# All stages of a three-stage decoder layer in one block, with the quantised linears' weights stored turned

### What does this kernel compute?

```
# 1. attention with low-rank query and key/value, 16 heads, rotary part, causal softmax
q = rmsnorm(x @ q_a.T) @ q_b.T;  kv = rmsnorm(ckv) @ kv_b.T
probs = softmax(mask(q . k * SCALE));  x = layernorm(x + (probs @ v) @ o.T)

# 2. two SmoothQuant linears with silu between
def _smooth_quant_linear(x, w):            # x [T, D], w [O, D]
    amax_x = max(abs(x), axis=0);  amax_w = max(abs(w), axis=0)
    s = sqrt(max(amax_x, EPS) / max(amax_w, EPS))
    xs = x / s;  ws = w * s
    x_scale = max(max(abs(xs), axis=-1), EPS) / 127
    w_scale = max(max(abs(ws), axis=-1), EPS) / 127
    x_q = clip(round(xs / x_scale));  w_q = clip(round(ws / w_scale))
    return x_q @ w_q.T * x_scale * w_scale.T
h = _smooth_quant_linear(x, guw);  gate, up = split(h, 2)
x = layernorm(x + _smooth_quant_linear(silu(gate) * up, dw))

# 3. eight dense gated experts, each weighted per token by a router
weights = golden_weights(sigmoid(x @ Wr / temperature))       # top-2 fallback
x = layernorm(x + sum_e weights[e] * ((silu(x @ Wg[e]) * (x @ Wu[e])) @ Wd[e]))
```

### Which lines change?

- Attention, quantised linears and experts become programs that run one after the other on each engine inside one block; semaphores now order what the block's end ordered.
- The probabilities of head 0 are scaled by VectorE and those of head 1 by ScalarE; GpSimd scales from head 2 on.
- The two quantised weights come from the host transposed, with their input columns on partitions. Column maxima are then reductions along a row and need no turning in attention. The factor s is a value for each partition: VectorE and ScalarE multiply by it, TensorE turns the scaled weights into PSUM banks, VectorE takes the row maxima there, ScalarE rounds from there, and TensorE turns them again for the product.
- GpSimd now rounds two token tiles of the first linear and makes three of the four gated products, and no longer makes low parts of expert 1's weights, which VectorE makes inside the expert stage.
- The logits and their turned copy lie in the banks of expert 1, so that only expert 1's first down product waits for them, and the routing steps come one block later.

```diff
-TOP_SLOTS = (TOP_SLOT + KD, TOP_SLOT + KD + KI)
...
-    if j in TOP_SLOTS:
-        steps.append(("tops", TOP_SLOTS.index(j)))
...
+                        if (j, rest[0]) == (1, (0, 1)):
+                            act.wait_ge(inv_ready, 2)
+                            act.wait_ge(probs_ready, 1)
+                            for q in range(QB):
+                                row = probs_at(1, q, 0, SEEN[q])
+                                last = nc.scalar.activation(row, row, ACT.Copy, scale=row_inv[:, 1, q:q + 1])
+                            last.then_inc(probs_ready, 1)
...
-                at = slice(k * P, (k + 1) * P)
+                w, ready = ((g.w1, g.w1_in), (g.w2, g.w2_in))[i]
                 dve.wait_ge(ready, 16)
-                nc.vector.tensor_reduce(out[:, at], w[:, :, at].rearrange("p t k -> p k t"), AX_X, ALU.max,
-                                        apply_absolute_value=True).then_inc(top_part, 1)
+                nc.vector.tensor_reduce(g.w_tops[:, n:n + 1], w[:, k, :], AX_X, ALU.max,
+                                        apply_absolute_value=True).then_inc(g.w_tops_ready, 1)
...
+                            dve.wait_ge(inv_ready, 1)
+                            for q in range(QB):
+                                row = probs_at(0, q, 0, SEEN[q])
+                                last = nc.vector.tensor_scalar(row, row, row_inv[:, 0, q:q + 1], None, ALU.mult)
+                            last.then_inc(probs_ready, 1)
...
+            NORMALISED_ELSEWHERE = 2
...
-                normalise(j)
+                if j >= NORMALISED_ELSEWHERE:
+                    normalise(j)
...
+        z_bank, w_bank = g.bank[4:8], (g.bank[4:8], [g.bank[k] for k in (4, 5, 6, 7)])
+        inverse_bank, step_bank = (g.bank[0], g.bank[5]), (g.bank[4], g.bank[2])
...
+            sp.wait_ge(g.front_mm, len(USES))
...
-                pe.wait_ge(factor_ready, 2 * i + 1)
-                spread(nc, scale_bank, factor[:, 1], g.ident, n).then_inc(spread_mm, 1)
+                keep_busy(nc, g, z_bank[3], 8 if i == 0 else 5)
                 pe.wait_ge(factor_ready, 2 * i + 2)
-                spread(nc, inverse_bank, factor[:, 0], g.ident, n).then_inc(spread_mm, 1)
-                keep_busy(nc, g, g.bank[7], 16 if i == 0 else 6)
-                def turn_tokens(half):
-                    for t in range(2 * half, 2 * half + 2):
-                        if half:
-                            pe.wait_ge(back_rounded, t - 1)
-                        else:
-                            pe.wait_ge(x_rounded, 2 * i + t + 1)
-                        for k in range(n):
-                            last = nc.tensor.transpose(x_bank[t][:, k * P:(k + 1) * P], hidden[:, t, k * P:(k + 1) * P],
-                                                       g.ident[:])
-                        last.then_inc(x_turned, 1)
...
+                spread(nc, inverse_bank[i], factor[:, 0], g.ident, n).then_inc(spread_mm, 1)
+                for k in range(n):
+                    if k < VECTOR_CHUNKS[i]:
+                        pe.wait_ge(z_dve, sum(VECTOR_CHUNKS[:i]) + k + 1)
+                    else:
+                        pe.wait_ge(z_act, i * (KD - VECTOR_CHUNKS[0]) + k - VECTOR_CHUNKS[i] + 1)
+                    for t in range(KD):
+                        last = nc.tensor.transpose(z_rows(i, t)[:, k * P:(k + 1) * P], w[:, k, t * P:(t + 1) * P], g.ident[:])
+                        if k == n - 1:
+                            last.then_inc(z_mm, 1)
+                keep_busy(nc, g, x_bank[1 if i == 0 else 3], 12 if i == 0 else 5)
...
+                    pe.wait_ge(w_rounded, KD * i + (t + 1 if i == 0 or t < 2 else 2 * (t // 2 + 1)))
+                    if i and t == 1:
+                        pe.wait_ge(inverse_read, 2)
+                    for k in range(n):
+                        last = nc.tensor.transpose(w_bank[i][t][:, k * P:(k + 1) * P], w_round[:, t, k * P:(k + 1) * P],
...
-                act.wait_ge(spread_mm, 2 * i + 1)
-                nc.scalar.activation(w_row[:, 0:width], scale_bank[:, 0:width], ACT.Copy).then_inc(row_copied, 1)
+                act.wait_ge(factor_ready, 2 * i + 1)
+                for k in range(VECTOR_CHUNKS[i], n):
+                    nc.scalar.activation(w[:, k, :], w[:, k, :], ACT.Copy, scale=factor[:, 1, k:k + 1]).then_inc(z_act, 1)
                 if i == 0:
                     act.wait_ge(inverse_read, 1)
-                    nc.scalar.activation(inverse_row[:], inverse_bank[:], ACT.Copy).then_inc(inverse_copied, 1)
-                for f in range(2 * i, 2 * i + 2):
-                    act.wait_ge(g.gate_up_in[1][f], 16)
-                    for kind in range(2):
-                        nc.scalar.activation(g.gate_up_hi[1][:, f, kind], g.gate_up_raw[1][:, f, kind],
-                                             ACT.Copy).then_inc(early_hi, 1)
-                for t in range(2):
-                    act.wait_ge(x_per, 2 * i + 1)
-                    row = hidden[:, t, 0:width]
-                    nc.scalar.activation(row, row, ACT.Copy, bias=ROUND, scale=per[:, 0, t:t + 1]).then_inc(x_rounded, 1)
-                for t in range(2, KD):
+                    nc.scalar.activation(inverse_row[:], inverse_bank[0][:], ACT.Copy).then_inc(inverse_copied, 1)
+                    round_ahead(range(2))
+                for t in range(KD):
                     act.wait_ge(w_per, i + 1)
-                    row = w[:, t, 0:width]
-                    nc.scalar.activation(row, row, ACT.Copy, bias=ROUND, scale=per[:, 1, t:t + 1]).then_inc(w_rounded_act, 1)
-                def lower_tokens(half):
-                    for t in range(2 * half, 2 * half + 2):
-                        act.wait_ge(x_turned, rows_before(i) + t + 1)
+                    nc.scalar.activation(w_round[:, t, 0:width], z_rows(i, t), ACT.Copy, bias=ROUND,
+                                         scale=per[:, 1, t:t + 1]).then_inc(w_rounded, 1)
...
+            round_ahead(range(2, KF))
...
-            def gate(t):
-                dve.wait_ge(silu_done, t + 1)
-                nc.vector.tensor_tensor(gated[:, t, :], gated[:, t, :], hidden[:, t, INNER:], ALU.mult).then_inc(gated_ready, 1)
...
+                for k in range(VECTOR_CHUNKS[i]):
+                    nc.vector.tensor_scalar(w[:, k, :], w[:, k, :], factor[:, 1, k:k + 1], None, ALU.mult).then_inc(z_dve, 1)
...
+                for t in range(0, KD, 1 + i):
+                    dve.wait_ge(z_mm, KD * i + t + 1 + i)
+                    rows = z_rows(i, t) if i == 0 else z_bank[2 + t // 2][:].rearrange("p (t k) -> p t k", t=2)
+                    w_max = chain.mark(nc.vector.tensor_reduce(rowmax[:, 1, t:t + 1 + i], rows, AX_X, ALU.max,
+                                                               apply_absolute_value=True))
+                chain.after(w_max)
+                w_step = steps(1, every)
+                chain.after(w_step)
+                inverses(1, every, w_per)
...
+                    last_row = gated[:, QB - 1, :]
+                    for t in range(QB - 1):
+                        column_maxima(1, KI, t)
+                        if t == 0:
+                            dve.wait_ge(silu_done, QB)
+                            nc.vector.tensor_tensor(last_row, last_row, hidden[:, QB - 1, INNER:],
+                                                    ALU.mult).then_inc(gated_dve, 1)
+                    last = column_maxima(1, KI, QB - 1)
...
-            for i, w, n, tiles in LINEARS:
-                pool.wait_ge(row_copied, i + 1)
-                for t in range(KD - 1):
-                    nc.gpsimd.tensor_tensor(w[:, t, :], w[:, t, :], w_row[:, 0:n * P], ALU.mult).then_inc(w_scaled, 1)
-                if i == 0:
-                    pool.wait_ge(inverse_copied, 1)
-                    for t in range(2, QB):
-                        nc.gpsimd.tensor_tensor(hidden[:, t, :], g.res[:, t, :], inverse_row[:], ALU.mult).then_inc(x_scaled, 1)
-                for n in range(4 * i, 4 * i + 4):
-                    f, kind = divmod(n, 2)
-                    pool.wait_ge(early_hi, n + 1)
-                    nc.gpsimd.tensor_tensor(g.gate_up_lo[1][:, f, kind], g.gate_up_raw[1][:, f, kind],
-                                            g.gate_up_hi[1][:, f, kind].bitcast(F32), ALU.subtract).then_inc(g.early_lo, 1)
+                norm.apply(nc, g.res[:, t, :], t).then_inc(g.second_normed, 1)
+        def gpsimd_program(pool):
+            pool.wait_ge(inverse_copied, 1)
+            for t in range(2, QB):
+                nc.gpsimd.tensor_tensor(hidden[:, t, :], g.res[:, t, :], inverse_row[:], ALU.mult).then_inc(x_scaled, 1)
+            pool.wait_ge(x_per, 1)
+            for t in range(2):
+                row = hidden[:, t, :]
+                nc.gpsimd.tensor_scalar(row, row, per[:, 0, t:t + 1], ROUND, ALU.mult, ALU.add).then_inc(x_round_pool, 1)
+            for t in range(QB - 1):
+                pool.wait_ge(silu_done, t + 1)
```

(153 more changed lines are left out.)

193 lines of the change are left out of this document (86 added, 107 removed).

### What did one profiled run look like?

One profiled execution on the slowest core, in us unless ns is written; L12 is line 12 of the kernel. 1 busy time (PEld: TensorE's weight loads), 2 busy tenths in 40 slices (PEclk: granted clock), 3 DMA queues, 4 the chain that ended last, 5 costly groups with the idle time before them and its releaser, 6 DMA issues. The chain is left out here.

```text
span 473.3 us, 6892 instructions; the slowest of 8 cores (456.4 to 473.3 us)
## 1 busy us (share of the span) xinstructions
PE 442.6 (94%) x2463; PEld 379.5 (80%) x2467; DVE 299.5 (63%) x672; ACT 249.4 (53%) x528; POOL 191.7 (40%) x164
## 2 busy tenths in 40 slices
PE   7999879999999999999999976868899999999993
PEld 4888758888888888888888844536799999999993
DVE  4485345556656667655665679884578767666725
ACT  5545554655655746666555316662765544554422
POOL 0162796475875877969565109060000000000000
PEclk9877777888888889999999997979999999999997
DMA  8993012020120211101000029500346446630001
GB/s 212 288 323 140 5 55 61 2 100 18 56 63 0 75 43 57 45 2 55 1 0 1 1 95 329 201 0 23 113 134 222 134 179 222 187 127 0 1 1 44
DMA packets 17265, 42.79 MB, mean 90 GB/s; under 512 B 2128, under 2 KB 4432, under 8 KB 17232
## 3 DMA queue, kind: packets, MB, share of 16 engines
q1 hardware_dynamic: 17232, 42.36, 27.7%
HBM read 41.83 MB, written 0.52 MB: 89 GB/s over the span
## 5 line engine op out<-in xcount | busy, mean ns | idle before, releaser
L903 POOL TENSOR_SCALAR probs<-probs,row_inv 128x128 f32<-128x128 f32 (+1 forms) x64 | 68.3, 1084 | 16.6 <-DVE row_inv L790 15.9
L94 PE MATMUL bank<-xt_hi,gate_up_low 128*128 128x256 f32 x252 | 71.3, 283 | 0.0
L93 PE MATMUL bank<-xt_lo,gate_up_hi 128*128 128x256 f32 x252 | 71.3, 283 | 0.0
L92 PE MATMUL bank<-xt_hi,gate_up_hi 128*128 128x256 f32 x252 | 71.3, 283 | 0.0
L699 ACT ACTIVATE probs<-probs,neg_max 128x256 f32<-128x256 f32 (+1 forms) x64 | 35.8, 560 | 33.4 <-DVE neg_max L781 32.6
L92 PEld LDWEIGHTS bank<-xt_hi,gate_up_hi 128*128 128x128 f32 x252 | 48.2, 191 | 1.3
L93 PEld LDWEIGHTS bank<-xt_lo,gate_up_hi 128*128 128x128 f32 x252 | 48.2, 191 | 1.1
L94 PEld LDWEIGHTS bank<-xt_hi,gate_up_low 128*128 128x128 f32 x252 | 48.2, 191 | 0.0
L796 DVE TENSOR_TENSOR pt_lo<-bank,pt_hi 128x512 fp32r<-128x512 f32 (+1 forms) x64 | 28.5, 485 | 25.6 <-ACT pt_hi L707 25.5
L1456 ACT ACTIVATE silu<-bank 128x256 f32<-128x256 f32 x32 | 12.3, 383 | 56.0 <-PE bank L94 56.0
L781 DVE CUSTOM_DVE_ANT_0 probs<-bank,mask,query_inverse 128x256 f32<-128x256 f32 (+1 forms) x64 | 32.9, 547 | 10.8 <-PE bank L587 10.7
(11 more groups left out here) (293 smaller groups left out, 1247.6 us busy)
## 6 DMA issues: line engine op xcount, KB each, us to landing
gate_up<-in_w_gu SPq DMA_DIRECT2D x32, 512.0 KB, 5.0
down<-in_w_d SPq DMA_DIRECT2D x8, 1024.0 KB, 7.9
vo_w<-in_vo_w SPq DMA_DIRECT2D x8, 640.0 KB, 4.0
qk_w<-in_qk_w SPq DMA_DIRECT2D x8, 512.0 KB, 3.4
rope_w<-in_rope_w SPq DMA_DIRECT2D x8, 192.0 KB, 2.4
x_t<-in_x_t SPq DMA_DIRECT2D x4, 256.0 KB, 6.1
wa<-in_w_a SPq DMA_DIRECT2D x4, 256.0 KB, 6.4
res<-in_x SPq DMA_DIRECT2D x1, 1024.0 KB, 12.6
```

Of the source, the lines that this page charges most:

```text
L92: nc.tensor.matmul(out, w_hi, x_hi, start=start, stop=False)
L93: nc.tensor.matmul(out, w_hi, x_lo, start=False, stop=False)
L94: return nc.tensor.matmul(out, w_lo, x_hi, start=False, stop=stop)
L903: last = nc.gpsimd.tensor_scalar(row, row, row_inv[:, j % 2, q:q + 1], None, ALU.mult)
```

### How fast was the old version?

| | before |
|---|---|
| median of 3 runs | 475.05 us (473.85 to 475.86) |
| profiled execution's own time | 475.29 us |
| its span (slowest core, core 6) | 473.3 us |
| spans of the 8 cores | 456.4 to 473.3 us, granted clock 0.975 to 0.908 |
| busy PE / DVE / ACT / POOL | 442.6 / 299.5 / 249.4 / 191.7 us |
| PE, 60 to 180 us | 116.8 of 120 us busy, granted clock 0.81 |
| PE, 270 to 324 us | 42.4 of 54 us busy, granted clock 0.87 |
| PE, 340 to 456 us | 116.0 of 116 us busy, granted clock 1.00 |

### What was predicted before the run?

It took PE to bound attention and the experts, and the quantised linears to be a chain through all engines. 5 + 2.5 + 2 + 1 + 1.2 = 11.7 us gave about 463.5 us; likeliest 464.5, 8 in 10 between 456 and 471.

### Did it help?

The edit saved 3.7% of the run time.

| | before | after |
|---|---|---|
| median | 475.31 us (473.85 to 475.86, 4 runs) | 458.25 us (458.01 to 458.71, 4 runs) |
| ratio | | 0.9633, 95% interval 0.9591 to 0.9674 |
| span of the profiled execution, slowest core | 473.3 us (core 6) | 456.7 us (core 4) |
| busy PE / DVE / ACT / POOL | 442.6 / 299.5 / 249.4 / 191.7 us | 434.2 / 293.8 / 250.2 / 170.5 us |

The change took 17 us off: 3.6% by the medians, 3.7% by the ratio. Four events that both programs have cut the span into stretches: the aggregate of the first layer norm's statistics (the end of attention), ScalarE's square root for the second layer norm (the end of the quantised linears), its root for the last one, and the end.

The account below looks back on a forecast made before the run.

Parts of the forecast that it names:

- First heads of attention: Attention: PE's 2.0 and 2.5 us waits behind GpSimd's scaling go, with the clock falls behind them; 5 us net.
- The giving back: Attention: ScalarE and VectorE carry the scaling ahead of the next head's rounding, estimated to give back 2 us.
- The 0.5 us promised for the maxima that are no longer turned: Attention: without the turned maxima PE has some 0.5 us less work.
- Quantised linears: Both linears: 2.5 us from the first and 2 us from the second, the latter at half width with shorter gating.
- The step on the first linear: First linear: weight steps about 3 us sooner, maxima from PSUM about 2.48 us, ScalarE rounding four tiles; 2.5 us kept.
- Joins: Between the stages: two block ends vanish, an estimated 1 us in all.
- Experts: Expert stage: PE's 1.7 us wait for the routing goes, less a possible 0.5 us at the start; 1.2 us.
- the 0.5 us feared for VectorE's added low parts: Experts' start: expert 1's low parts, now VectorE's, fit below PE's pace but may cost 0.5 us.
- The lower clock feared in attention: Attention: less idle time may bring a lower granted clock, so the likeliest time was 464.5 us, not 463.5 us.

### Why was the prediction right, and where its sum was short?

The change made the kernel 17 us faster (475.31 to 458.25 us, ratio 0.9633, interval 0.9591 to 0.9674). The prediction said 464.5 us with a range of 456 to 471: the way and the range held, and its sum of 11.7 us was some 5 us short, for one reason above the others: the quantised linears gave 8.2 us where it had 4.5.

**The main cause is work taken off GpSimd at two places, about 9 of the 16.6 us between the two traces: 5.0 us at the first two heads of attention and 4.1 us in the quantised linears.** At the first place PE (TensorE) waited for GpSimd itself; at the second, GpSimd held up VectorE.

- **First heads of attention, predicted 5 us, right.** The step said that PE's waits of 2.0 us (probabilities) and 2.5 us (low weights queued behind their scaling) would go, with the half clock behind them, that ScalarE and VectorE would give 2 us back, and that 0.5 us would come from maxima no longer turned there. The end of attention moved from 276.0 to 270.0 us, 0.6 us of it by the missing block end. With only this scaling put back into the changed kernel the ratio rose from 0.9633 to 0.9738, 5.0 us (2 to 8 us by the intervals), both waits came back (3.4 and 2.7 us), and PE ran at half clock behind each. The giving back is there too: PE waits 2.1 us in slot 1 for a low part, because ScalarE scales head 1 for 1.92 us first. PE's waits for such low parts grew from 0.9 to 3.0 us in all, 2.1 us.

```profile
53.09 1.92 ACT L718 ACTIVATE probs<-probs,row_inv 128x128 f32<-128x128 f32 x4 [0.96 <-DVE row_inv L777]
...
54.91 0.57 ACT L668 ACTIVATE q_hi<-bank 128x512 fp32r<-128x512 f32 x1
...
56.60 0.42 PE L92 MATMUL bank<-pt_hi,val_hi 128*128 128x256 f32 x1 [2.14 <-DVE pt_lo L783]
```

  These are lines of the changed kernel's timeline (start us, us, engine, what): the rounding of the queries and the turned probabilities stand behind ScalarE's four scalings. The 0.5 us promised for the maxima that are no longer turned is there as well, if less firmly: with the heads' scaling off GpSimd, attention took 255.2 us with the maxima turned in it and 253.8 us without (1.2 us less on the median core). With the scaling back on GpSimd the slowest core showed nothing of it (260.4 without, 260.2 to 260.3 us with them), and the median core 1 us less, the missing block end included.

- **Quantised linears, predicted 4.5 us, measured 8.2 us: the mis-sized term.** The first linear had 2.5 us and gave 4.8, the second had 2 us and gave 3.4. The step on the first linear had its beginning right: the weight steps were to come 3 us sooner, with maxima from PSUM at 2.48 us, and they came 2.6 us sooner (12.4 against 15.0 us after the end of attention), the maxima taking 2.48 us. The step then took some of it back for ScalarE's four roundings. Instead the stretch from the weight steps to the first product shrank as well, from 7.6 to 5.5 us. The traces show another branch there: in both kernels the first product follows 2.3 to 2.4 us behind the inverse of the last token steps, and that came 4.7 us sooner, at 15.6 in place of 20.3 us.

  What the sum left out is that the change takes the low parts of expert 1's weights off GpSimd here. In the kernel before, two VectorE roundings took 2.65 us. With only those subtractions moved away they took 0.88 us, the last token steps were inverted 2.8 us sooner and the first product came 2.1 us sooner; the second linear gained about as much, and the two took 41.9 in place of 46.0 us, 4.1 us. A sign of it stood in the trace before the change: a tensor_scalar of two numbers a partition took 1.23 us, where the same form with GpSimd idle takes 0.17 us.

- **The half clock inside the linears** (0.50 at 292 to 296 us and 312 to 318 us before, 1.00 after) was the obvious rival. With more filler matmuls, which held it at 1.00 in the kernel before, the first product came at the same distance, 22.7 us, and the two linears shrank by 1.0 us in all: PE at half speed was still faster than the VectorE chain that it waited for in the first linear. The Trainium skill's page "TensorE: Matmul & The Clock Gate", section "What's actually happening", has the two states 1.2 and 2.4 GHz, set by how busy PE has been. The trace agrees: the readings of 0.50 and 1.00 are these two levels, 0.50 came after PE had stood idle for 3.0 us, and with the idle time filled it did not come.

- **The turned weights themselves are worth 3.1 us.** With all the rest of the change (and added filler) in the kernel before, the linears took 40.9 us, and in the changed kernel 37.8 us. This is a remainder, and GpSimd's row products, which are gone with the turning, are in it.

- **Joins, predicted 1 us, measured 1.3 us**: with the three blocks restored, VectorE idles 0.57 us at the first and the way from the second root to the experts' first product is 0.7 us longer.

- **Experts, predicted 1.2 us, measured 1.8 us**: the stretch fell by 2.5 us in the pair, of which 0.7 is the join. PE's 1.7 us wait for the routing went, and the 0.5 us feared for VectorE's added low parts was not lost. With the logits alone moved the stretch took 144.6 us, and with the low parts too 144.5 us. The low parts alone would not have been free: PE's wait for the routing grew from 1.7 to 2.4 us on all eight cores, and the stretch took 147.2 us on the two cores whose clock stayed at 1.00, 148.5 us on two where it fell to half behind that wait, and 150.3 us on the four where it had also fallen once before, against 146.4 us before. On those four, the slowest among them, the 4.1 us gained in the linears were all but lost again, and the time did not move (458.99 us in one execution, beside 458.96 to 460.0 us before).

- **The lower clock feared in attention did not come**: on the slowest cores the granted clock was 0.81 from 76 to 170 us in both traces.

The sum as measured: 5.4 (attention without its join) + 4.1 (low parts) + 1.0 (clock) + 3.1 (turned weights) + 1.3 (joins) + 1.8 (routing) = 16.7 us, against 16.6 us between the traces. It has to come out close, as three of its terms are what was left of a stretch: attention, the turned weights and the routing. What stays open is whether the parts weigh the same in the changed kernel; only the heads and the blocks were undone there, and the others were added to the kernel before.

### What carries over to other kernels?

A VectorE instruction that takes several times its usual duration for its shape names a hidden cost: look at what GpSimd does in that moment, and count it when a change moves GpSimd's work. Ask of each moved piece who stands behind it in its new queue: here the same subtractions gained 4.1 us where they were taken away and, where they arrived, lost 0.8 us to the longer wait and up to 3.9 us with the half clock, until a second edit took the waiting product off that queue. Look at all cores of a trace before such a loss is put down to the edit: one execution held cores with no, one and two falls of the clock. A half clock beside a slow stretch is a cause only if PE is what the stretch waits for; filler is a cheap test.

### What did the hardware show?

GpSimd slowed VectorE by whole instructions, and not every kind. While GpSimd subtracted at 1.33 us each (5.33 us for four), VectorE's two tensor_scalar of 128x512 f32 took 2.65 us, 1.33 us each, against 0.44 us each with GpSimd idle; one of 128x2 took 1.23 against 0.17 us; a reduction of 128x1024 took 1.21 us either way. The Trainium skill's page "SBUF — State Buffer", section "SBUF: two separate sides", says that VectorE and GpSimd share a port pair as an exclusive lock held for a whole instruction, which VectorE needs in a two-port mode or with two SBUF inputs. The durations agree: each of the three tensor_scalar ended within 0.3 us after the subtraction that was under way when it started, some 0.8 to 1.1 us late, and the reduction was not held up. In which mode they ran the traces do not tell.

The clock in attention stood at 0.81 from 76 to 170 us on some cores and at 1.00 on others of the same execution (cores 4 and 5 of the kernel before: 0.975 and 0.974 over the span, 456.4 and 456.7 us). The Trainium skill's page "TensorE: Matmul & The Clock Gate", section "Seeing it yourself", tells of a peak-current limiter that takes a whole die to 13/16 of the clock. The level agrees, 0.81. That it takes the whole die does not, as in the kernel before cores 6 and 7 of the same die had 0.908 and 0.916 over the span.
